# Operands in PSUM for the convolution and the second cumulative sum, and the norms' statistics on ScalarE

### What is the reference?

```python
def layernorm(x): return (x - mean(x)) / sqrt(var(x) + 1e-5)      # over the 256 channels
x = x + mamba(layernorm(x))     # H: project to 2x512, causal convolution of 4 taps + silu, state scan of 16 states, gate
x = x + ffn(layernorm(x))       # F: silu(x@wg) * (x@wu) @ wd, 768 hidden
x = x + rwkv(layernorm(x))      # K: below, 1024 channels
x = x + ffn(layernorm(x))       # R: the same ffn again

# the convolution:  xc[:, t] = silu(conv_b + sum over k = 0..3 of conv_w[:, k] * xs[:, t - 3 + k])
# the attention:    e = exp(clip(K - w * t_left)); eu = exp(clip(U + K))
#                   A = shift(cumsum(e * V)) + eu * V;  B = shift(cumsum(e)) + eu;  out = (sigmoid(R) * A / B) @ Wo.T + bo
```

### Which lines change?

The raw input of the convolution is no longer copied to SBUF: ScalarE's first tap (now the one of the current token) and VectorE's three further ones read the projection's bank, shifted on the output side. The product of values and exponentials is written in two operations, one of them into the bank that holds the values, and the second cumulative sum reads that bank. The norms' sums, squared differences, deviations and shifts are made on ScalarE; VectorE and GpSimd have no part in them. The lists of units of all engines are new throughout (ORDER, not shown), with the feed-forward gates and ups alternating.

```diff
+            def sum_up(f, i, src, spare):
+                for t in range(2 * (i % 2), 2 * (i % 2) + 2):
+                    act.activation(spare[:, t, :], src[:, t, :], ACT.Identity, accum_out=total[f][:, t:t + 1])\
+                        .then_inc(n_total[f].sem, 1)
+            def sum_squares(f, seq, i, src, spare):
+                part = slice(2 * (i % 2), 2 * (i % 2) + 2)
+                act.wait_ge(n_total[f].sem, at(n_total[f], seq, 2 * (i + 1)))
+                act.activation(minus_mean[f][:, part], total[f][:, part], ACT.Identity, scale=-1.0 / C)\
+                    .then_inc(n_mean[f].sem, 1)
+                act.wait_ge(n_mean[f].sem, at(n_mean[f], seq, i + 1))
+                for t in range(2 * (i % 2), 2 * (i % 2) + 2):
+                    act.activation(spare[:, t, :], src[:, t, :], ACT.Square, bias=minus_mean[f][:, t:t + 1],
+                                   accum_out=squares[f][:, t:t + 1]).then_inc(n_squares[f].sem, 1)
+            def deviation(f, seq, i):
+                part = slice(2 * (i % 2), 2 * (i % 2) + 2)
+                act.wait_ge(n_squares[f].sem, at(n_squares[f], seq, 2 * (i + 1)))
+                need("natural_log_exp_and_others")
+                act.activation(rstd[f][:, part], squares[f][:, part], ACT.Ln, bias=eps[:, 0:1], scale=1.0 / C)\
+                    .then_inc(n_log[f].sem, 1)
+                act.wait_ge(n_log[f].sem, at(n_log[f], seq, i + 1))
+                act.activation(rstd[f][:, part], rstd[f][:, part], ACT.Exp, scale=-0.5).then_inc(n_rstd[f].sem, 1)
+                act.wait_ge(n_rstd[f].sem, at(n_rstd[f], seq, i + 1))
+                for t in range(2 * (i % 2), 2 * (i % 2) + 2):
+                    last = act.activation(shift[f][:, t:t + 1], minus_mean[f][:, t:t + 1], ACT.Identity,
+                                          scale=rstd[f][:, t:t + 1])
+                last.then_inc(n_shift[f].sem, 1)
...
-                            act.copy(xs[:, i, TAPS - 1:], src[:, :]).then_inc(xs_ready.sem, 1)
...
-                        act.wait_ge(xs_ready.sem, at(xs_ready, m, i + 1))
-                        act.activation(xc[:, i, :], xs[:, i, 0:T], ACT.Identity, bias=col("conv_b", i),
-                                       scale=col("conv_w", TAPS * i)).then_inc(first_tap.sem, 1)
+                        src = full(m_full, m, "p_in", i)
+                        act.activation(xc[:, i, :], src[:, :], ACT.Identity, bias=col("conv_b", i),
+                                       scale=col("conv_w", TAPS * i + TAPS - 1)).then_inc(first_tap.sem, 1)
...
-                        dve.scalar_tensor_tensor(xc[:, j, :], xs[:, j, tap:tap + T], col("conv_w", i), xc[:, j, :],
+                        dve.scalar_tensor_tensor(xc[:, j, back:], src[:, 0:T - back],
+                                                 col("conv_w", TAPS * j + TAPS - 1 - back), xc[:, j, back:],
                                                  ALU.mult, ALU.add).then_inc(conv_tap.sem, 1)
...
-                        dve.scalar_tensor_tensor(rows(i, "ev", "euv"), src[:, :].unsqueeze(1).to_broadcast([P, 2, T]),
-                                                 col("bv", i), rows(i, "e", "eu"), ALU.add, ALU.mult)\
-                            .then_inc(ev_ready.sem, 1)
+                        dve.scalar_tensor_tensor(kv[:, row(i, "euv"), :], src[:, :], col("bv", i), kv[:, row(i, "eu"), :],
+                                                 ALU.add, ALU.mult).then_inc(ev_ready.sem, 1)
+                        dve.scalar_tensor_tensor(src[:, :], src[:, :], col("bv", i), kv[:, row(i, "e"), :],
+                                                 ALU.add, ALU.mult).then_inc(ev_ready.sem, 1)
...
-                        dve.tensor_tensor_scan(sums[:, 1, 1:], ones[:, 0:1].to_broadcast([P, T]), kv[:, row(i, "ev"), :], 0.0,
-                                               ALU.mult, ALU.add).then_inc(ev_summed.sem, 1)
+                        dve.tensor_tensor_scan(sums[:, 1, 1:], ones[:, 0:1].to_broadcast([P, T]),
+                                               ps_r[BANK[r, "p_v", i]][:, :], 0.0, ALU.mult, ALU.add).then_inc(ev_summed.sem, 1)
...
-                "hp_turn": (n_turned["h"], i + 1), "p_in": (xs_ready, i + 1) if i < JD else (sz_ready, i - JD + 1),
+                "hp_turn": (n_turned["h"], i + 1), "p_in": (conv_tap, TAP_DONE[TAPS * i + TAPS - 1]) if i < JD else (sz_ready, i - JD + 1),
...
-                "p_k": (eu_ready, i + 1), "p_v": (ev_ready, i + 1), "a_rec": (wkv_ready, i + 1), "p_wo": (wo_read, i + 1),
+                "p_k": (eu_ready, i + 1), "p_v": (ev_summed, i + 1), "a_rec": (wkv_ready, i + 1), "p_wo": (wo_read, i + 1),
```

More of the change, by code:

```diff
@@ L75 @@
     "p_wo2": 4, "s_wkv": CT, "s_wo": 2, "v_esum": CT, "v_ev": CT, "v_evsum": CT, "v_kd": CT, "v_den": CT, "v_newton": CT, "v_wkv": CT, "v_wo": 4,
-    "g_rstd_r": 2, "ra_gate": FM, "ra_norm": 2, "ra_turn": KC, "rp_down": 2, "rp_down2": 2, "rp_gate": FM,
-    "rp_turn": KC, "rp_turn2": KC, "rp_up": FM, "rs_ffn": FM, "rv_down": 2, "rv_shift": 2, "rv_stats": 2, "rv_aggr": 2, "rv_eps": 2, "rv_up": FM,
+    "ra_sum": 2, "ra_square": 2, "ra_std": 2, "ra_gate": FM, "ra_norm": 2, "ra_turn": KC, "rp_down": 2, "rp_down2": 2, "rp_gate": FM,
+    "rp_turn": KC, "rp_turn2": KC, "rp_up": FM, "rs_ffn": FM, "rv_down": 2, "rv_up": FM,
     "s_out": 1,
 }
-NUMBERS = {"v_mix": (1, 2, 0), "v_tap": TAP_ORDER, "v_hc": tuple(i for i in range(STEPS) if not by_pool(i)),
+NUMBERS = {"v_mix": (1, 2, 0), "a_in": tuple(range(JD, 2 * JD)), "v_tap": TAP_ORDER, "v_hc": tuple(i for i in range(STEPS) if not by_pool(i)),
            "g_hc": tuple(i for i in range(STEPS) if by_pool(i))}
@@ L107 @@
[L107 to L116, removed]
@@ L575, in hybrid_block @@
         a_logs = kv[:, 0, 0:NA * JD * NST].rearrange("p (a n) -> p a n", a=NA)
-        stats = {f: sb(f + "_stats", [P, TT, 6]) for f in "hfr"}
-        moments = {f: sb(f + "_moments", [P, TT, 2]) for f in "hfr"}
-        var_eps = {f: sb(f + "_var_eps", [P, TT]) for f in "hfr"}
+        total = {f: sb(f + "_total", [P, TT]) for f in "hfr"}
+        squares = {f: sb(f + "_squares", [P, TT]) for f in "hfr"}
+        minus_mean = {f: sb(f + "_minus_mean", [P, TT]) for f in "hfr"}
         rstd = {f: sb(f + "_rstd", [P, TT]) for f in "hfr"}
@@ L622, in hybrid_block @@
         wkv_loaded = [signal(f"wkv_loaded{k}", 32 * len(range(k, CT, WS))) for k in range(WS)]
-        n_stats = {f: signal(f"{f}_stat", TT * n) for f, n in NORMS.items()}
-        n_moments = {f: signal(f"{f}_mom", TT * n) for f, n in NORMS.items()}
-        n_var = {f: signal(f"{f}_var", 2 * n) for f, n in NORMS.items()}
+        n_total = {f: signal(f"{f}_total_done", TT * n) for f, n in NORMS.items()}
+        n_mean = {f: signal(f"{f}_mean", 2 * n) for f, n in NORMS.items()}
+        n_squares = {f: signal(f"{f}_squares_done", TT * n) for f, n in NORMS.items()}
+        n_log = {f: signal(f"{f}_log", 2 * n) for f, n in NORMS.items()}
         n_rstd = {f: signal(f"{f}_rstd_done", 2 * n) for f, n in NORMS.items()}
@@ L674, in hybrid_block @@
         clipped = signal("clipped", CT)
-        ev_ready = signal("ev_ready", CT, first=CT)
+        ev_ready = signal("ev_ready", 2 * CT, first=2 * CT)
         e_summed = signal("e_summed", CT)
@@ L891, in _ @@
             pool.memset(sums[:, :, 0:1], 0.0).then_inc(pool_const.sem, 1)
-            pool.wait_ge(pool_const.sem, 7)
-            def norm(f, seq, i):
-                pool.wait_ge(n_var[f].sem, at(n_var[f], seq, i + 1))
-                part = slice(2 * (i % 2), 2 * (i % 2) + 2)
-                pool.tensor_tensor(rstd[f][:, part], var_eps[f][:, part], minus_half[:, part], ALU.pow)\
-                    .then_inc(n_rstd[f].sem, 1)
+            pool.wait_ge(pool_const.sem, 6)
             def run(units):
@@ L992, in run @@
                     m = s = f = r = t
-                    if unit == "ha_norm":
+                    if unit == "ha_sum":
+                        prev = before(m)
+                        if i == 0:
+                            act.wait_ge(x_loaded.sem, at(x_loaded, m, 16))
+                            if prev is not None:
+                                act.wait_ge(dt_ready.sem, at(dt_ready, prev, JD))
+                        sum_up("h", i, xin, xn_spare)
+                    elif unit == "ha_square":
+                        sum_squares("h", m, i, xin, xn_spare)
+                    elif unit == "ha_std":
+                        deviation("h", t, i)
+                    elif unit == "ha_norm":
                         normalize("h", m, i, xin, xin)
-                    elif unit == "fa_norm":
+                    elif unit == "fa_sum":
                         prev = before(f)
@@ L998, in run @@
                             act.wait_ge(f_full.sem, FULL[prev, "p_recept", CT - 1])
-                        normalize("f", f, i, xr, xnf)
+                        if i < 2:
+                            act.wait_ge(post_read.sem, at(post_read, f, i + 1))
+                        else:
```

(75 more changed lines are left out.)

584 lines of the change are left out of this document (271 added, 313 removed), and 117 rows, old and new, of tables (BANKS, ORDER).

### What does the profiler show before the change?

How to read it: one execution, slowest core, us unless ns; L and a number is a source line. 1 busy time by engine, 2 the same in 40 slices (tenths; PEclk the granted TensorE clock), 3 DMA queues, 4 the chain that set the end, 5 groups by cost and what they waited for, 6 DMA issues and landing times. The chain is left out here.

```text
span 1871.3 us, 18954 instructions
## 1 busy us (share of the span) xinstructions
PE 1489.6 (80%) x4800; PEld 720.6 (39%) x4800; DVE 1646.3 (88%) x2109; ACT 1178.2 (63%) x1705; POOL 1389.5 (74%) x1035
## 2 busy tenths in 40 slices
PE   4262358778879888989979798988989697988987
PEld 1120113333435335443535345443635253445454
DVE  3299899999999989999999999999999999994571
ACT  3674457676658765877567575876677356743621
POOL 0669997986997698886987679886988876761340
PEclk8685669899989889999989899999999898999999
DMA  7533434522434432452334434362335222211210
GB/s 230 213 120 107 157 118 154 188 94 92 146 101 160 149 121 90 128 190 96 117 115 156 137 96 137 118 211 87 113 109 172 90 80 94 94 55 49 62 40 29
DMA packets 167614, 225.20 MB, mean 120 GB/s; under 512 B 13457, under 2 KB 104082, under 8 KB 167506
## 3 DMA queue, kind: packets, MB, share of 16 engines
q1 hardware_dynamic: 167506, 223.99, 36.8%
HBM read 179.90 MB, written 39.85 MB: 117 GB/s over the span
## 5 line engine op out<-in xcount | busy, mean ns | idle before, releaser
L932 POOL TENSOR_TENSOR bu<-rep,bc 128x512 f32<-128x512 f32 x512 | 696.3, 1383 | 107.0 <-PE ps_y L1435 102.2
L1248 DVE TENSOR_TENSOR_SCAN ps_d<-ps_d,bu 128x512 f32<-128x512 f32 x384 | 458.1, 1212 | 59.7 <-POOL bu L932 50.3
L1076 ACT ACTIVATE ps_d<-rep,scale_a 128x512 f32<-128x512 f32 x512 | 337.9, 683 | 209.9 <-DVE bu L1255 186.6
L1384 PE MATMUL ps_r<-xT,wgu 128*128 128x512 f32 x768 | 360.0, 611 | 25.1 <-ACT kv L1113 6.6
L975 ACT ACT_TABLE_LOAD x191 | 245.1, 1283 | 76.5 <-PE ps_r L1384 29.7
L1384 PE MATMUL ps_r<-mix,wkv 128*128 128x512 f32 x512 | 254.4, 640 | 40.3 <-DVE mix L1316 16.2
L1255 DVE TENSOR_TENSOR bu<-ps_d,bc 128x512 f32<-128x512 f32 x384 | 252.3, 674 | 0.5
L1435 PE MATMUL ps_y<-bu,sel 128*32 128x512 f32 x1024 | 156.3, 686 | 118.9 <-DVE bu L1255 78.5
L1384 PEld LDWEIGHTS ps_r<-xT,wgu 128*128 128x128 f32 x768 | 144.2, 194 | 229.3 <-issue 220.5
L937 POOL TENSOR_TENSOR bu<-bu,bc 128x512 f32<-128x512 f32 x128 | 174.9, 1367 | 49.4 <-DVE bu L1248 48.8
L949 POOL TENSOR_TENSOR kv<-sums,kv 128x1024 f32<-128x1024 f32 x64 | 150.8, 2357 | 77.4 <-DVE sums L1345 45.3
(11 more groups left out here) (98 smaller groups left out, 2077.8 us busy)
## 6 DMA issues: line engine op xcount, KB each, us to landing
rep<-dd_scratch SPq DMA_DIRECT2D x128, 512.0 KB, 4.6
wgu<-gu_scratch SPq DMA_DIRECT2D x96, 256.0 KB, 2.7
bc<-bc_scratch SPq DMA_DIRECT2D x64, 256.0 KB, 3.6
dd_scratch<-xs SPq DMA_DIRECT2D x32, 512.0 KB, 3.4
wo<-w_o_dram SPq DMA_DIRECT2D x16, 512.0 KB, 3.9
win<-w_in_dram SPq DMA_DIRECT2D x64, 128.0 KB, 2.2
wr<-w_r_dram SPq DMA_DIRECT2D x64, 128.0 KB, 2.6
wkv<-w_k_dram SPq DMA_DIRECT2D x64, 128.0 KB, 2.3
```

The source lines that it names most:

```text
L932: pool.tensor_tensor(bu[:, i % BU, :], rep[:, g % REP, 1, :], bc[:, 0, q, :], ALU.mult)\
L1076: act.activation(ps_d[D_BANK[i]][:, :], rep[:, g % REP, 0, :], ACT.Exp, scale=scale_a[:, a, NQ * j + q:NQ * j + q + 1]).then_inc(decay_rea ...
L1248: dve.tensor_tensor_scan(states, d[:, :], bu[:, i % BU, :], 0.0, ALU.mult, ALU.add)\
L1384: last = pe.matmul(dst, lhs, rhs, start=n == 0, stop=n == len(pairs) - 1)
```

### How long did it take before?

| | before |
|---|---|
| time, median of 3 | 1877.59 us |
| the profiled execution's time / span | 1873.11 us / 1871.3 us |
| VectorE busy | 1646.3 us (88%) |
| TensorE busy, mean granted clock | 1489.6 us (80%), 0.904 |
| GpSimd busy | 1389.5 us (74%) |
| ScalarE busy, table loads among it | 1178.2 us (63%), 191 loads of 245.1 us |
| DMA moved | 225.20 MB, 120 GB/s |
| VectorE in the norms, all its lines (L1175, L1182, L1188, L1195) | 120.4 us |
| GpSimd in the norms (L898) | 48.3 us |

### Did it help?

Change in run time: -3.4%.

The changed kernel takes 1813.11 us (median; 1811.84 to 1817.44) beside 1877.59 us before: a ratio of 0.9663, 95% interval 0.9645 to 0.9682, faster by 64.5 us.

The account below looks back on a forecast made before the run. VectorE, 97% busy between 234 and 1638 us, was taken to set the pace there, not at the ends. 1877.59 - 135 (VectorE) + 28 (TensorE and banks) + 5 (ends) gave about 1776 us, range 1722 to 1832 us.

Parts of the forecast that it names:

- the forecast had 135: Stretch that VectorE bounds, 234 to 1638 us: about three quarters of the net 176 us leave VectorE there, 135 us.
- some 107: Same stretch: the 135 us off VectorE, less the 28 us that TensorE and its banks take back in the sum.
- VectorE is busy for 97% of the stretch, and so sets the pace.: Between 234 and 1638 us VectorE is busy 1357.19 of 1404.00 us, so it bounds that stretch, not the ends.
- 176 us of work leave VectorE.: VectorE, whole kernel: taps, second cumulative sum and norms' work go, the split product costs some; net about 176 us.
- the taps: Convolution on VectorE: 96 taps go from 1105 to 731 ns with the shifted input in PSUM, 36 us less.
- the second cumulative sum: VectorE: 64 scans go from 1644 to 1212 ns by reading PSUM, 28 us less.
- the split product: Exponentials times values on VectorE: one operation of 1273 ns becomes two of about 700 ns, costing 8 us.
- the norms: VectorE: the norms' statistics, aggregates, sums with epsilon and shifts, 120 us, go entirely.
- TensorE and its four banks take back some 25 to 30 us.: Stretch with 135 us gone: TensorE would fill 94%; it and its four shared banks, held longer, return 25 to 30 us.
- ScalarE had room, and so stays below the limit.: ScalarE, whole kernel: new norm activations add about 190 us net, near 1370 us in all, without making it the limit.
- The way to the other side: Banks starve TensorE, norms delay decays: 64 norm halves at about 3 us, 192 against 176 us; near 1890 us; slower, chance 0.05.
- The ends: Before and behind the stretch the norm is a chain on ScalarE of about the old length; 5 us lost.

### Why was the prediction right about the gain, and which step of it missed?

The time, 1813.1 us, lies within the range that was given (1722 to 1832 us) and 37 us above its likeliest case of 1776 us. The main cause of the gain is that VectorE is occupied for 136 us less in the long stretch with the state scans (1352.5 to 1216.8 us); the forecast had 135. What missed is how much of it arrived: 62 us, not some 107. And what left was for the greater part not work: about 110 of the 136 us were waits for GpSimd inside VectorE's operations, as is worked out below.

- **"VectorE is busy for 97% of the stretch, and so sets the pace."** It was idle for only 46 of 1399 us. But some 120 us of its 1353 busy us were waits, so that its own work filled 88% of the stretch, and 90% after the change. A microsecond put on it does come through: with the norms' sums and squared differences put back on VectorE, 90 us of work, the changed kernel took 87 us more, though ScalarE had 124 us less. With the convolution read from SBUF again it took 32 us more, for 23 us on VectorE and 20 us on ScalarE. But 92 us of copies on ScalarE cost as much, and 44 us taken off VectorE in the stretch gave 10. In the changed kernel, then, VectorE isn't the one engine that sets the pace, and in the kernel before no run tested it.
- **"176 us of work leave VectorE."** 168 us in the page. The single terms hold: the taps 35 us less (36 foretold), the second cumulative sum 28 (28), the split product 14 more (8), the norms 120. Two operations that were not forecast, the first cumulative sum and the mixing of neighbouring tokens, lost another 23 us, and about as much is lost again because successive operations overlap less. That the stretch's part came out as foretold is in part luck: it was put at three quarters of 176 us, and was four fifths of 168.

The forecast priced the taps and the second cumulative sum by operations that read PSUM, and the prices were right. But an operand in PSUM doesn't make the operation itself much faster. Before the change one tap took 719 ns at the least and 747 ns at the median, and 2172 ns at the most, by the view of the line (minimum, median, maximum):

```profile
L1241 DVE SCALAR_TENSOR_TENSOR xc<-xs,par,xc x96: 719/747/2172, 22.4 to 1286.2; 128x512 f32<-128x512 f32 x96
```

and after it

```profile
L1228 DVE SCALAR_TENSOR_TENSOR xc<-ps_r,par,xc x96: 716/736/750, 23.4 to 1301.1; 128x511 f32<-128x511 f32 x32, 128x510 f32<-128x510 f32 x32, 128x509 f32<-128x509 f32 x32
```

The median moved by 11 ns, the mean by 370: what went is the long cases. They show in operations that the diff leaves alone too. The first cumulative sum, which reads two tiles in SBUF in both kernels, fell from 1540 to 1279 ns, and GpSimd's product of 512 tiles from 1383 to 1281 ns. VectorE and GpSimd had been holding one another up. The Trainium skill, page "SBUF — State Buffer", section "SBUF: two separate sides", says that a VectorE operation with two inputs in SBUF and a GpSimd operation that reads SBUF use a shared pair of ports under an exclusive lock, and that the loser waits for the whole instruction. The trace agrees. The longest tap began while GpSimd was in a product of 1024 elements and ended 0.55 us behind it, and GpSimd's next product, 1.27 us at the median, took 1.59 us, since it began before the tap was done (timeline of the kernel before: start, duration):

```profile
1256.87 2.79 POOL L949 TENSOR_TENSOR kv<-sums,kv 128x1024 f32<-128x1024 f32 x1
1258.04 2.17 DVE L1241 SCALAR_TENSOR_TENSOR xc<-xs,par,xc 128x512 f32<-128x512 f32 x1
1259.74 1.59 POOL L955 TENSOR_TENSOR kv<-kv,yr 128x512 f32<-128x512 f32 x1
```

Of the 96 taps before the change, 45 began while an operation of GpSimd ran, and 42 of these are the long ones; none of the other 51 took more than 752 ns. With the operand in PSUM 44 taps and 55 of the 64 second cumulative sums began beside a running operation of GpSimd, and not one was longer for it. In the whole kernel before, 199 operations of VectorE took over 60 ns more than the shortest of their group, and all of them had begun while GpSimd worked; in the kernel after there are 15. What they took above the shortest, an estimate of the waits from the durations in the trace, is in the stretch with the scans some 120 us before and 12 us after; for GpSimd, against the median, 91 and 13 us. So VectorE's own work in the stretch fell by about 26 us (1231 to 1205 us), and its waits, inside operations and between them, by 36 us (167 to 132 us). These two are the 62 us. That GpSimd lost 125 us, 48 of them its power operations and most of the rest shorter products, was not foreseen.

- **"TensorE and its four banks take back some 25 to 30 us."** This is the step that failed. 74 us were taken back, and not by TensorE: with half of the gate and up matmuls left out the last state scan came 4 us earlier, and with the convolution's banks freed at once VectorE still stood idle for 129 us of the stretch.
- **"ScalarE had room, and so stays below the limit."** Its load was forecast well (165 us more, 190 foretold; it is 82% busy in the stretch), and the new work in it cost little: with the norms' statistics left out the kernel took 12.6 us less. But 18% idle was not room for more. With 92 us of further copies ahead of the norms the kernel took 96 us more, and VectorE waited longer for its decays and reciprocals. In the changed kernel these waits are 53 us, before it 20 us.
- **The way to the other side, each of 64 norm halves delaying the decays by 3 us, 192 us in all.** With the statistics left out the last state scan came 11 us earlier, which is 0.2 us for each half.
- **The ends, 5 us lost.** The end behind the last scan grew by 1 us.

What holds VectorE at 91% now is not the load of any one engine. With the norms' statistics left out, half of the gate and up matmuls, two small operations of VectorE and two of GpSimd cut short, the kernel took 12.6, 20.6, 11.4 and 4.0 us less, each alone, and 59 us less with all four, in which engines are relieved by 66 to 184 us. In all these kernels VectorE idled for 111 to 154 us of the stretch. Work added to VectorE or ScalarE cost its full time, work taken off gave back a small part of it. That fits fixed lists of units, in which each engine waits at set places for its partners: a unit that comes late pushes all behind it, and one that is ready early finds its partner still at work. This is argued from what the other runs leave over; it isn't shown, as no kernel with the new work in other lists was run.

How the gain splits between the operations and the new lists stays open. The convolution's part undone costs 31.6 us and the statistics' 86.6 us, 118 us together, more than the 64.5 us of the whole change, so the parts don't add up in lists made for the whole. The second cumulative sum was not undone, and the new work was not tried in the old lists. New lists can also change how often VectorE and GpSimd meet, and so a part of the waits that went may be theirs: that the first cumulative sum waits less, with its own operands where they were, could be either.

### What carries over to other kernels?

Before counting on the busy time of an operation, or reading an engine at 97% as full, look at minimum and median beside the mean: a mean far above the median can be a wait on another engine inside the operation. Here such waits were some 120 of VectorE's 1353 busy us, and taking them away, by an operand moved to PSUM and small operations moved to a third engine, shortened operations on both engines. What is taken off an engine arrives only until its neighbours' hand-overs show: 136 us off VectorE gave 62 us, and ScalarE, at 82%, had no room for more in a fixed order. And price a change of a tightly ordered kernel both ways, by adding load and by taking it off: here one microsecond more cost about one, and one less gave 0.2 at the most.

### What did the runs show of the hardware?

- VectorE's waits for GpSimd fall on tiny operations too. The sum with epsilon on 128x2 elements took 134 ns at the least and 1209 ns at the most in the first norm; the long cases, 26 of 64 over all norms, all began while GpSimd worked and ended within 0.03 us behind it. The statistics over 128x256 in one input stayed between 386 and 429 ns. From the line views of the kernel before:

```profile
L1188 DVE TENSOR_SCALAR h_var_eps<-h_moments x16: 134/241/1209, 11.2 to 1176.8; 128x2 f32<-128x2 f32 x16
```

```profile
L1175 DVE BATCH_NORM_STATS2 f_stats<-xr x64: 390/408/428, 224.2 to 1712.6; 128x6 f32<-128x256 f32 x64
```

- An accumulating activation on ScalarE is two instructions: 405 ns for the sum of 128x256 elements (501 ns for the squares, with a bias per partition) and 188 ns for the reading of the accumulator, which overlaps its successor in part. The normalising activation, with bias and scale per partition and without the accumulator, took 589 ns.
- TensorE's granted clock fell when matmuls were left out: from 0.95 to 0.91 in the stretch with the scans (TensorE's share of busy time went from 88% to 82%), and the groups that were left as they were took a little longer, as the products ps_y with 732 instead of 690 ns. The clock has two levels, 1.2 and 2.4 GHz, and the figure is the mean over the stretch.
